# The way into the slots of a soft mixture of experts: where two softmax subtractions are done

## The chip, the cores and the metric

The kernel runs on one core of a Trainium2 chip, as one launch. The metric is the device time of that launch in microseconds. TensorE (PE in the profile) multiplies matrices into PSUM; VectorE (DVE), ScalarE (ACT) and GpSimd (POOL) work on SBUF; SyncE (SP) issues transfers. Each engine runs its own list of instructions in order, and the lists wait for each other through semaphores.

## The reference

Four layers run one after the other; each adds a mixer times a gated feed-forward part to x. The change is in the feed-forward part of the third layer, a soft mixture of 64 experts with 32 slots each:

```python
logits = (einsum('tzd,ed->tze', x, phi_w) + phi_b).reshape(t, z, n, p)   # t z = 2048 tokens, n = 64, p = 32
D = softmax(logits, axis=3)        # over the slots of an expert: dispatch weights
C = softmax(logits, axis=2)        # over the experts of a slot: combine weights
X_tilde = einsum('tznp,tzd->npd', D, x)
X_tilde = clip(X_tilde, -33000.0, 65000.0)
...
Y = einsum('tznp,npH->tzH', C, Y_tilde)
```

Both softmaxes subtract a maximum first: D the maximum of each expert's 32 slots (64 maxima a token), C the maximum of each slot over 64 experts (32 maxima a token).

## The kernel before

`soft_slots` (L2480) runs the third layer's feed-forward part in stages, and its first one, `slots_in`, makes logits, dispatch weights, the slots' inputs and the unnormalised combine weights. It handles the 2048 tokens in 16 blocks of 128 tokens, one token a partition, 2048 logits a token in the free dimension, stored expert by expert (32 slots of an expert side by side, so a slot's 64 values lie 32 apart). All orders are written out by hand, one list an engine; n is the block.

- **TensorE**: `logits(n+2)` (L2574, four chunks of 512 columns, each a bias product at L2579 and a product at L2581), `turn(n)` (16 transposes of the combining exponentials, L2590), every fourth block `turn_factor` (L2605), `add_slots(n)` (four products with the dispatch weights, L2597). The transposes wait for `e2_ready`, `add_slots` for `disp_ready`.
- **ScalarE**: two stores of logits (L2639), `exp_combine(n)` (L2647, over all 2048 columns, after `d2_ready`), two more stores, four stores of turned blocks (L2655), `exp_dispatch(n+1)` (L2643, after `d1_ready`).
- **VectorE**: sum of the dispatch exponentials per expert (L2715) and its reciprocal (L2717); then for block n+1 the slot maxima (L2702) and the dispatch subtraction (L2706); the expert maxima of block n+2 (L2696); last, after `half_ready`, the sum per slot (L2726), every fourth block with a reciprocal (L2729).
- **GpSimd**: the dispatch weights, exponential times reciprocal (L2746); the half-sum of the combining exponentials (L2753, 1024 columns plus 1024 columns); the combining subtraction of block n+1 in place (`shift`, L2740).

`logit` has a ring of four buffers; `disp`, `m1`, `m2` and `r1` have two. SyncE spills each turned block to `combine` in DRAM and waits for all spills at the stage's end. After the stage's last block VectorE clips the slots' inputs out of PSUM (L2732), and the next stage begins.

Of the kernel before, what the change touches and what calls it, by code (L numbers as in the profile page):

```python
# [27 lines left out]
ALU = mybir.AluOpType  # L28
ACT = mybir.ActivationFunctionType
AX = mybir.AxisListType  # L30

P = 128
# [6 lines left out]
BLK = TOK // P  # L39
# [18 lines left out]
SLOTS, PS = 2048, 32  # L58
NX = SLOTS // PS
# [2444 lines left out]
def slots_in(core, phi, factor, slots):  # L2504
# [14 lines left out]
    RING, BANKS, SLOT_BANK = 4, 4, 4  # L2519
    HALF_W = SLOTS // 2  # L2520
    logit, disp = area.take(RING, SLOTS), area.take(2, SLOTS)
# [10 lines left out]
        core.sem(f"sin_{n}") for n in (  # L2532
            "turned_x", "xt", "logit", "logit_stored", "m1", "m2", "d1", "d2", "e1", "e2", "s1", "r1", "disp", "slot", "half",
            "s2", "r2", "wide", "wide_turned", "factor", "turned", "turned_stored", "clipped"))
    spilled = [core.sem(f"sin_spilled{n}") for n in range(2)]
    by_expert = lambda a: a.rearrange("p (n k) -> p n k", k=PS)
    by_slot = lambda a: a.rearrange("p (n k) -> p k n", k=PS)
    per_expert = lambda v: v.unsqueeze(2).broadcast_to([P, NX, PS])
    per_slot = lambda v: v.unsqueeze(1).broadcast_to([P, NX, PS])
    part = lambda c: slice(c * 512, (c + 1) * 512)  # L2540


# [10 lines left out]
    with nc.Block() as block:  # L2553

        @block.sync
        def _(sp):
            sp.dma_start(bias, core.dram["phi_parts"]).then_inc(bias_loaded, 16)
            for m in range(BLK):
                sp.wait_ge(turned_stored, (m + 1) * NC)
                sp.dma_start(core.dram["combine"][m], stage[:, m % 2]).then_inc(spilled[m % 2], 16)  # L2560
            for n in range(2):
                sp.wait_ge(spilled[n], 16 * BLK // 2)
# [63 lines left out]
        @block.scalar  # L2626
        def _(act):
            def store_x(c):
                act.wait_ge(turned_x, c + 1)
                act.activation(xt[:, c * TW:(c + 1) * TW], ps[:, banks_of["x", c + 1], :], ACT.Copy).then_inc(xt_ready, 1)  # L2630

            def store(m, parts=range(NC)):
                for c in parts:
                    n = m * NC + c + 1
                    act.wait_ge(logit_ready, n)
                    if c == 0 and m >= RING:
                        act.wait_ge(turned, (m - RING + 1) * NC)
                        act.wait_ge(half_ready, m - RING + 1)
                    act.activation(logit[:, m % RING, part(c)], ps[:, banks_of["logit", n], :], ACT.Copy).then_inc(logit_stored, 1)  # L2639

            def exp_dispatch(m):
                act.wait_ge(d1_ready, m + 1)
                act.activation(disp[:, m % 2], disp[:, m % 2], ACT.Exp).then_inc(e1_ready, 1)  # L2643

            def exp_combine(n):
                act.wait_ge(d2_ready, n + 1)
                act.activation(logit[:, n % RING], logit[:, n % RING], ACT.Exp).then_inc(e2_ready, 1)  # L2647

            def store_turned(n):
                if n >= 2:  # L2650
                    act.wait_ge(spilled[n % 2], 16 * (n // 2))
                for c in range(NC):
                    k = n * NC + c + 1
                    act.wait_ge(turned, k)
                    act.activation(stage[:, n % 2, part(c)], ps[:, banks_of["turned", k], :], ACT.Copy).then_inc(turned_stored, 1)  # L2655

            def widen(q):
                act.wait_ge(r2_ready, q + 1)
                if q >= 1:
                    act.wait_ge(wide_turned, q)  # L2660
                act.activation(wide.rearrange("p b (a k) -> p b a k", k=PS), s2[:, q % 2].unsqueeze(2).broadcast_to([P, TB, P // PS, PS]),
                               ACT.Copy).then_inc(wide_ready, 1)

            def store_factor(q):
                act.wait_ge(wide_turned, q + 1)
                act.activation(factor[:, q * TW:(q + 1) * TW], ps[:, banks_of["factor", q + 1], :], ACT.Copy).then_inc(factor_ready, 1)

            store_x(0)
            store(0)
            store(1)  # L2670
            for c in range(1, TURNS):
                store_x(c)
            exp_dispatch(0)
            for n in range(BLK):
                if n + 2 < BLK:
                    store(n + 2, range(NC // 2))
                exp_combine(n)
                if n + 2 < BLK:
                    store(n + 2, range(NC // 2, NC))
                if n % TB == 0 and n > 0:  # L2680
                    widen(n // TB - 1)
                store_turned(n)
                if n % TB == 0 and n > 0:
                    store_factor(n // TB - 1)
                if n + 1 < BLK:
                    exp_dispatch(n + 1)
            widen(TURNS - 1)
            store_factor(TURNS - 1)

        @block.vector  # L2690
        def _(dve):
            def expert_maxima(m):
                dve.wait_ge(logit_stored, (m + 1) * NC)
                if m >= 2:
                    dve.wait_ge(d1_ready, m - 1)
                dve.tensor_reduce(m1[:, m % 2], by_expert(logit[:, m % RING]), AX.X, ALU.max).then_inc(m1_ready, 1)  # L2696

            def slot_maxima(m):
                a = logit[:, m % RING]
                if m >= 2:  # L2700
                    dve.wait_ge(d2_ready, m - 1)
                dve.tensor_reduce(m2[:, m % 2], by_slot(a), AX.X, ALU.max).then_inc(m2_ready, 1)  # L2702
                dve.wait_ge(m1_ready, m + 1)
                if m >= 2:
                    dve.wait_ge(slot_added, m - 1)
                dve.tensor_tensor(by_expert(disp[:, m % 2]), by_expert(a), per_expert(m1[:, m % 2]), ALU.subtract).then_inc(d1_ready, 1)  # L2706

            expert_maxima(0)
            slot_maxima(0)
            expert_maxima(1)  # L2710
            for n in range(BLK):
                dve.wait_ge(e1_ready, n + 1)
                if n >= 2:
                    dve.wait_ge(disp_ready, n - 1)
                dve.tensor_reduce(r1[:, n % 2], by_expert(disp[:, n % 2]), AX.X, ALU.add).then_inc(s1_ready, 1)  # L2715
                dve.wait_ge(s1_ready, n + 1)
                dve.reciprocal(r1[:, n % 2], r1[:, n % 2]).then_inc(r1_ready, 1)  # L2717
                if n + 1 < BLK:
                    slot_maxima(n + 1)
                if n + 2 < BLK:  # L2720
                    expert_maxima(n + 2)
                q = n // TB
                dve.wait_ge(half_ready, n + 1)
                if n % TB == 0 and q >= 2:
                    dve.wait_ge(wide_ready, q - 1)
                dve.tensor_reduce(s2[:, q % 2, n % TB], by_slot(ts), AX.X, ALU.add).then_inc(s2_ready, 1)  # L2726
                if n % TB == TB - 1:
                    dve.wait_ge(s2_ready, n + 1)
                    dve.reciprocal(s2[:, q % 2], s2[:, q % 2]).then_inc(r2_ready, 1)  # L2729
            dve.wait_ge(slot_added, BLK)  # L2730
            for c in range(NC):
                dve.tensor_scalar(slots[:, part(c)], ps[:, SLOT_BANK + c, :], -33000.0, 65000.0, ALU.max, ALU.min).then_inc(clipped, 1)  # L2732

        @block.gpsimd
        def _(pool):
            def shift(m):
                pool.wait_ge(m2_ready, m + 1)
                pool.wait_ge(d1_ready, m + 1)
                a = by_expert(logit[:, m % RING])
                pool.tensor_tensor(a, a, per_slot(m2[:, m % 2]), ALU.subtract).then_inc(d2_ready, 1)  # L2740

            shift(0)
            for n in range(BLK):
                pool.wait_ge(r1_ready, n + 1)
                a = by_expert(disp[:, n % 2])
                pool.tensor_tensor(a, a, per_expert(r1[:, n % 2]), ALU.mult).then_inc(disp_ready, 1)  # L2746
                pool.wait_ge(e2_ready, n + 1)
                if n + 1 < BLK:
                    pool.wait_ge(d1_ready, n + 2)
                if n >= 1:  # L2750
                    pool.wait_ge(s2_ready, n)
                e = logit[:, n % RING]
                pool.tensor_tensor(ts, e[:, 0:HALF_W], e[:, HALF_W:SLOTS], ALU.add).then_inc(half_ready, 1)  # L2753
                if n + 1 < BLK:
                    shift(n + 1)


# [505 lines left out]
```

## Time and profile before

| what | us |
|---|---|
| median of three runs | 1510.09 |
| lowest and highest of them | 1506.75 and 1514.77 |
| profiled execution | 1505.61 |
| its span, first to last instruction | 1503.9 |
| busy: TensorE / VectorE / GpSimd / ScalarE | 1152.6 / 879.7 / 652.9 / 587.1 |
| stage `slots_in` (985.76 to 1218.45) | 232.69 |

The busy figures are sums over stages with different limits, so they do not say what bounds this stage. The windows of the stage, and the order of time on each engine in one block, do. In timeline rows a number in square brackets is the time that the engine was idle before the instruction, and the arrow names what ended it.

### The profile page before, as it was taken

How to read it: one execution, taken by the hardware profiler on the slowest of the kernel's cores; microseconds unless marked ns; L12 is line 12 of the kernel's file. 1: busy time of each engine (PE TensorE's matmuls, PEld its weight loads, DVE VectorE, ACT ScalarE, POOL GpSimd, SP SyncE). 2: the span in 40 equal slices, each digit the busy share in tenths (PEclk: the TensorE clock that was granted, in tenths of full speed). 3: DMA queues.
4: the chain of work that ended last, by engine and by line, in shares of the span. 5: the costliest groups of instructions: out<-in, count | busy, mean ns of one | idle time of the engine just before them, and what ended most of it. 6: DMA issues, size and time to landing. Idle time of an engine off the chain costs nothing. (4 is left out here: it accounts for less than half of the span.)

```text
span 1503.9 us, 22057 instructions
## 1 busy us (share of the span) xinstructions
PE 1152.6 (77%) x8512; PEld 766.6 (51%) x8512; DVE 879.7 (58%) x1503; ACT 587.1 (39%) x1160; POOL 652.9 (43%) x632
## 2 busy tenths in 40 slices
PE   4135779995589687778899999689888658878865
PEld 3013647883466377644555555334333337645654
DVE  2775962333576411137787877369999949446222
ACT  3004112322168444332455555556656540235221
POOL 0016631331337156616355555237877727100562
PEclk9557999998589899979999999889999889968997
DMA  4901003002001155422100000001122228100342
GB/s 163 381 36 46 1 1 80 27 27 65 0 5 54 44 170 181 133 58 99 43 3 2 3 3 2 1 18 79 71 84 84 84 85 348 53 6 6 97 134 95
DMA packets 49579, 107.96 MB, mean 72 GB/s; under 512 B 6147, under 2 KB 35715, under 8 KB 44326
## 3 DMA queue, kind: packets, MB, share of 16 engines
q1 hardware_dynamic: 38838, 74.65, 14.0%
q0 software_dynamic: 10640, 31.93, 6.3%
q8 instruction: 68, 1.11, 0.3%
q14 instruction: 33, 0.27, 0.1%
HBM read 75.92 MB, written 40.32 MB: 77 GB/s over the span
## 5 line engine op out<-in xcount | busy, mean ns | idle before, releaser
L497 POOL DMA_INDIRECT slots<-work,slot_of x80 | 78.6, 983 | 194.6 <-SPq L1384 102.2
L2256 DVE TENSOR_REDUCE work<-banks 128x3 f32<-128x384 f32 x256 | 124.4, 550 | 52.7 <-PE banks L2145 52.7
L2213 ACT ACTIVATE work<-banks 128x384 f32<-128x384 f32 x256 | 104.9, 496 | 98.1 <-PE banks L2168 98.1
L2301 POOL TENSOR_SCALAR_AFFINE_SELECT work<-work 128x512 f32<-128x512 f32 x128 | 78.8, 640 | 63.2 <-ACT work L2213 63.2
L1537 PE MATMUL banks<-work 128*128 128x256 f32 x296 | 76.6, 404 | 38.3 <-DMA work<-in_l_rows,work 37.8
L1625 POOL DMA_INDIRECT choice_out<-work x74 | 72.0, 972 | 43.4 <-DVE work L1601 23.2
L1537 PEld LDWEIGHTS banks<-work 128*128 128x128 f32 x296 | 56.2, 200 | 51.1 <-issue 33.5
L1334 DVE TENSOR_TENSOR work<-work,banks 128x384 f32<-128x384 f32 x64 | 31.2, 488 | 86.7 <-PE banks L1269 74.6
L2740 POOL TENSOR_TENSOR work<-work 128x2048 f32<-128x2048 f32 x16 | 72.5, 4534 | 21.7 <-DVE work L2706 21.7
L1346 POOL DMA_INDIRECT choice_out<-work x40 | 38.5, 963 | 91.9 <-DVE work L1326 82.1
L2581 PE MATMUL banks<-big_a,xn 128*128 128x512 f32 x128 | 72.0, 645 | 0.0
L2590 PE MATMUL banks<-const,work 128*128 128x128 f32 x256 | 40.8, 327 | 36.0 <-ACT work L2647 36.0
L2285 POOL TENSOR_TENSOR work<-big_b,const 128x256 f32<-128x256 f32 x64 | 42.7, 672 | 57.6 <-PE banks L2168 57.6
L2131 PE MATMUL banks<-masked_bf,ident_bf 128*128 128x256 bf16 x256 | 55.0, 283 | 15.0 <-POOL work L2285 6.1
L1598 DVE TENSOR_TENSOR work<-banks,work 128x256 f32<-128x256 f32 x23 | 9.8, 425 | 96.4 <-PE banks L1545 96.4
L1899 DVE TENSOR_TENSOR work<-work,const 128x512 f32<-128x512 f32 x64 | 41.9, 697 | 34.4 <-ACT work L1845 34.4
L2746 POOL TENSOR_TENSOR work<-work 128x2048 f32<-128x2048 f32 x16 | 58.4, 3650 | 8.3 <-DVE work L2717 8.3
L2590 PEld LDWEIGHTS banks<-const,work 128*128 128x128 f32 x256 | 36.6, 172 | 49.0 <-ACT work L2647 49.0
L2597 PE MATMUL banks<-work,big_a 128*128 128x512 f32 x128 | 60.3, 615 | 1.1 <-POOL work L2746 0.6
L1845 ACT ACTIVATE work<-banks 128x384 f32<-128x384 f32 x128 | 53.3, 531 | 19.3 <-PE banks L1770 19.0
L1545 PEld LDWEIGHTS banks<-work 128*128 128x128 f32 x480 | 59.7, 193 | 2.1
L2181 PE MATMUL banks<-work 128*32 128x256 f32 (+1 forms) x1024 | 55.5, 335 | 6.0 <-POOL work L2301 5.7
(474 smaller groups left out, 2997.2 us busy)
## 6 DMA issues: line engine op xcount, KB each, us to landing
combine<-big_b SPq DMA_DIRECT2D x16, 1024.0 KB, 3.8
big_a<-combine SPq DMA_DIRECT2D x12, 1024.0 KB, 7.0
work<-choice_out SPq DMA_DIRECT2D x20, 256.0 KB, 4.4
work<-slots SPq DMA_DIRECT2D x37, 130.0 KB, 3.0
big_a<-in_expert_w SPq DMA_DIRECT2D x1, 4096.0 KB, 14.3
big_b<-combine SPq DMA_DIRECT2D x4, 1024.0 KB, 6.9
slots<-in_empty SPq DMA_DIRECT2D x1, 2990.0 KB, 29.3
slots<-in_empty SPq DMA_DIRECT2D x1, 2600.0 KB, 11.3
```

The source lines that it names most:

```text
L497: return pool.indirect_dma_start(core.dram[f"slots{layer}"], bass.IndirectOffsetOnAxis(ap=core.slot_of[:, n:n + 1], axis=0), core.rows_sen ...
L1537: pe.matmul(pair(m)[:, h, :], lhsT=w1[:, m % RING, h, :], rhs=x_t[:, m % 2, :], start=True, stop=True).then_inc(in_ready, 1)
L1545: mm = pe.matmul(ps[:, OUT_BANK + m % 2, s * D:(s + 1) * D], lhsT=hid[:, m % 2, at:at + P], rhs=w2[:, m % RING, h, :], start=(h == 0 and s ...
L1625: pool.indirect_dma_start(choice_out, bass.IndirectOffsetOnAxis(ap=to, axis=0), y[:, m % LONG, s * D:(s + 1) * D], None).then_inc(y_sent[m ...
L2213: act.activation(pt[:, w % P_RING, g, :], ps[:, banks_of["turned", n], 0:W3], ACT.Exp).then_inc(exp_ready, 1)
L2256: dve.tensor_reduce(m[:, j, g, :], ps[:, banks_of["score", n], 0:W3].rearrange("p (a k) -> p a k", a=3), AX.X, ALU.max, negate=True).then_ ...
L2301: ins = pool.affine_select(a, a, [[0, GROUPS], [1, P]], ALU.is_ge, 0.0, base=0, channel_multiplier=-1)
L2581: pe.matmul(ps[:, bank, :], lhsT=core.xn[:, m * P:(m + 1) * P], rhs=phi[:, part(c)], start=False, stop=True).then_inc(logit_ready, 1)
L2590: mm = pe.transpose(ps[:, bank, b * P:(b + 1) * P], logit[:, n % RING, at:at + P], core.c("ident"))
L2597: mm = pe.matmul(ps[:, SLOT_BANK + c, :], lhsT=xt[:, n * P:(n + 1) * P], rhs=disp[:, n % 2, part(c)], start=(n == 0), stop=(n == BLK - 1), ...
L2740: pool.tensor_tensor(a, a, per_slot(m2[:, m % 2]), ALU.subtract).then_inc(d2_ready, 1)
L2746: pool.tensor_tensor(a, a, per_expert(r1[:, n % 2]), ALU.mult).then_inc(disp_ready, 1)
```

## The change

VectorE now subtracts the expert maxima for the first 32 experts only, and GpSimd (`rest`) for the other 32, after VectorE's half. The slot maxima are stored negated. GpSimd's `shift` adds them for the first 16 slots of every expert only; the other 16 slots get theirs as the bias of 16 exponentials on ScalarE, one for each slot, over 64 values that lie 32 apart. `exp_dispatch` waits for both halves, the half-sum of a block comes after `rest` of the next block, and `m2` is kept until the exponentials have read it.

```diff
+    rest_ready = core.sem("sin_rest")
...
-    per_slot = lambda v: v.unsqueeze(1).broadcast_to([P, NX, PS])
+    PLAIN, BY_DVE = PS // 2, NX // 2
...
             def exp_dispatch(m):
                 act.wait_ge(d1_ready, m + 1)
+                act.wait_ge(rest_ready, m + 1)
                 act.activation(disp[:, m % 2], disp[:, m % 2], ACT.Exp).then_inc(e1_ready, 1)
 
             def exp_combine(n):
                 act.wait_ge(d2_ready, n + 1)
-                act.activation(logit[:, n % RING], logit[:, n % RING], ACT.Exp).then_inc(e2_ready, 1)
+                a = by_slot(logit[:, n % RING])
+                for k in range(PLAIN, PS):
+                    act.activation(a[:, k, :], a[:, k, :], ACT.Exp, bias=m2[:, n % 2, k:k + 1])
+                plain = by_expert(logit[:, n % RING])[:, :, 0:PLAIN]
+                act.activation(plain, plain, ACT.Exp).then_inc(e2_ready, 1)
...
                 if m >= 2:
                     dve.wait_ge(d1_ready, m - 1)
+                    dve.wait_ge(rest_ready, m - 1)
                 dve.tensor_reduce(m1[:, m % 2], by_expert(logit[:, m % RING]), AX.X, ALU.max).then_inc(m1_ready, 1)
...
                 if m >= 2:
-                    dve.wait_ge(d2_ready, m - 1)
-                dve.tensor_reduce(m2[:, m % 2], by_slot(a), AX.X, ALU.max).then_inc(m2_ready, 1)
+                    dve.wait_ge(e2_ready, m - 1)
+                dve.tensor_reduce(m2[:, m % 2], by_slot(a), AX.X, ALU.max, negate=True).then_inc(m2_ready, 1)
...
-                dve.tensor_tensor(by_expert(disp[:, m % 2]), by_expert(a), per_expert(m1[:, m % 2]), ALU.subtract).then_inc(d1_ready, 1)
+                dve.tensor_tensor(by_expert(disp[:, m % 2])[:, 0:BY_DVE], by_expert(a)[:, 0:BY_DVE],
+                                  m1[:, m % 2, 0:BY_DVE].unsqueeze(2).broadcast_to([P, BY_DVE, PS]), ALU.subtract).then_inc(d1_ready, 1)
...
+            def rest(m):
+                pool.wait_ge(d1_ready, m + 1)
+                pool.tensor_tensor(by_expert(disp[:, m % 2])[:, BY_DVE:NX], by_expert(logit[:, m % RING])[:, BY_DVE:NX],
+                                   m1[:, m % 2, BY_DVE:NX].unsqueeze(2).broadcast_to([P, NX - BY_DVE, PS]), ALU.subtract).then_inc(rest_ready, 1)
...
             def shift(m):
                 pool.wait_ge(m2_ready, m + 1)
-                pool.wait_ge(d1_ready, m + 1)
-                a = by_expert(logit[:, m % RING])
-                pool.tensor_tensor(a, a, per_slot(m2[:, m % 2]), ALU.subtract).then_inc(d2_ready, 1)
+                a = by_expert(logit[:, m % RING])[:, :, 0:PLAIN]
+                pool.tensor_tensor(a, a, m2[:, m % 2, 0:PLAIN].unsqueeze(1).broadcast_to([P, NX, PLAIN]), ALU.add).then_inc(d2_ready, 1)
...
+            rest(0)
+            pool.wait_ge(rest_ready, 1)
             shift(0)
             for n in range(BLK):
                 pool.wait_ge(r1_ready, n + 1)
                 a = by_expert(disp[:, n % 2])
                 pool.tensor_tensor(a, a, per_expert(r1[:, n % 2]), ALU.mult).then_inc(disp_ready, 1)
+                if n + 1 < BLK:
+                    rest(n + 1)
                 pool.wait_ge(e2_ready, n + 1)
-                if n + 1 < BLK:
-                    pool.wait_ge(d1_ready, n + 2)
                 if n >= 1:
                     pool.wait_ge(s2_ready, n)
                 e = logit[:, n % RING]
                 pool.tensor_tensor(ts, e[:, 0:HALF_W], e[:, HALF_W:SLOTS], ALU.add).then_inc(half_ready, 1)
                 if n + 1 < BLK:
+                    pool.wait_ge(rest_ready, n + 2)
                     shift(n + 1)
```

How the lists of instructions change is shown at two places. First GpSimd from the stage's start on, before (L2740 the combining subtraction, L2746 the dispatch weights, L2753 the half-sum):

```order
L2740 TENSOR_TENSOR work<-work 128x2048
L2746 TENSOR_TENSOR work<-work 128x2048
L2753 TENSOR_TENSOR work<-work 128x1024
L2740 TENSOR_TENSOR work<-work 128x2048
L2746 TENSOR_TENSOR work<-work 128x2048
L2753 TENSOR_TENSOR work<-work 128x1024
```

One block is three instructions, and the half-sum follows the dispatch weights directly. The same place on GpSimd after the change (L2746 is `rest`, L2752 the halved `shift`, L2760 the dispatch weights, L2767 the half-sum):

```order
L2746 TENSOR_TENSOR work<-work 128x1024
L2752 TENSOR_TENSOR work<-work 128x64x16
L2760 TENSOR_TENSOR work<-work 128x2048
L2746 TENSOR_TENSOR work<-work 128x1024
L2767 TENSOR_TENSOR work<-work 128x1024
L2752 TENSOR_TENSOR work<-work 128x64x16
L2760 TENSOR_TENSOR work<-work 128x2048
L2746 TENSOR_TENSOR work<-work 128x1024
```

A subtraction of 1024 columns now stands ahead of the half-sum in every block, and the combining subtraction covers 64 runs of 16 columns. Second, ScalarE from one dispatch exponential to the next, before (L2639 stores of logits, L2643 dispatch exponential, L2647 combining exponential, L2655 stores of turned blocks):

```order
L2643 ACTIVATE work<-work 128x2048
L2639 ACTIVATE work<-banks 128x512 x2
L2647 ACTIVATE work<-work 128x2048
L2639 ACTIVATE work<-banks 128x512 x2
L2655 ACTIVATE big_b<-banks 128x512 x4
L2643 ACTIVATE work<-work 128x2048
```

One combining exponential stands between the two pairs of stores. The same place on ScalarE after the change (L2640, L2645, L2651 with L2653, and L2661 in the same roles):

```order
L2645 ACTIVATE work<-work 128x2048
L2640 ACTIVATE work<-banks 128x512 x2
L2651 ACTIVATE work<-work 128x64 x16
L2653 ACTIVATE work<-work 128x64x16
L2640 ACTIVATE work<-banks 128x512 x2
L2661 ACTIVATE big_b<-banks 128x512 x4
L2645 ACTIVATE work<-work 128x2048
```

The one combining exponential has become 16 over 64 columns each and one over 64 runs of 16, at the same place between the stores of logits.

## Rows read from the trace of the kernel before

**Rows 1.** Windows, all engines: the span and four blocks (busy us, instructions, clock).

```profile
span 1503.9 us, 22057 instructions
...
1060.24:1113.71 53.47, 46.68 (x148) 20.67 (x148) 51.95 (x27) 33.07 (x43) 42.05 (x12) 0.97 0.19 79
```

**Rows 2.** Timeline, VectorE, one block: start, us, line, shapes, [idle <- releaser].

```profile
1030.27 2.27 DVE L2715 TENSOR_REDUCE work<-work 128x64 f32<-128x2048 f32 x1
...
1033.05 3.67 DVE L2702 TENSOR_REDUCE work<-work 128x32 f32<-128x2048 f32 x1
1036.62 2.39 DVE L2706 TENSOR_TENSOR work<-work 128x2048 f32<-128x2048 f32 x1
1038.93 2.27 DVE L2696 TENSOR_REDUCE work<-work 128x64 f32<-128x2048 f32 x1
1041.55 1.93 DVE L2726 TENSOR_REDUCE work<-work 128x32 f32<-128x1024 f32 x1 [0.35 <-POOL work L2753]
1043.40 2.27 DVE L2715 TENSOR_REDUCE work<-work 128x64 f32<-128x2048 f32 x1
```

**Rows 3.** Timeline, GpSimd, the same block.

```profile
1033.21 3.65 POOL L2746 TENSOR_TENSOR work<-work 128x2048 f32<-128x2048 f32 x1 [0.35 <-DVE work L2717]
1039.14 2.38 POOL L2753 TENSOR_TENSOR work<-work 128x1024 f32<-128x1024 f32 x1 [2.28 <-DVE work L2706]
1041.47 4.54 POOL L2740 TENSOR_TENSOR work<-work 128x2048 f32<-128x2048 f32 x1
```

**Rows 4.** Timeline, TensorE, then ScalarE, from one turn to the next.

```profile
1048.01 1.97 PE L2590 MATMUL banks<-const,work 128*128 128x128 f32 x16 [0.66 <-ACT work L2647]
1050.04 3.70 PE L2597 MATMUL banks<-work,big_a 128*128 128x512 f32 x8
...
1061.12 1.97 PE L2590 MATMUL banks<-const,work 128*128 128x128 f32 x16 [1.89 <-ACT work L2647]
...
1048.82 2.06 ACT L2655 ACTIVATE big_b<-banks 128x512 f32<-128x512 f32 x4
...
1056.53 0.60 ACT L2639 ACTIVATE work<-banks 128x512 f32<-128x512 f32 x1 [0.78 <-PE banks L2581]
1059.16 1.91 ACT L2647 ACTIVATE work<-work 128x2048 f32<-128x2048 f32 x1 [2.04 <-POOL work L2740]
```

**Rows 5.** Timeline, TensorE, slowed turns after waits of different length.

```profile
1034.86 3.57 PE L2590 MATMUL banks<-const,work 128*128 128x128 f32 x16 [1.89 <-ACT work L2647]
1038.26 3.60 PE L2597 MATMUL banks<-work,big_a 128*128 128x512 f32 x8
...
1168.06 3.53 PE L2590 MATMUL banks<-const,work 128*128 128x128 f32 x16 [1.90 <-ACT work L2647]
...
1195.28 3.57 PE L2590 MATMUL banks<-const,work 128*128 128x128 f32 x16 [7.36 <-ACT work L2647]
```

**Rows 6.** Windows, all engines, 2 us of a turn: granted clock after POOL.

```profile
1034.86:1036.86 2.00, 2.00 (x10) 2.00 (x11) 2.00 (x2) 1.51 (x3) 2.00 (x1) 0.50 0.00 0
1048.01:1050.01 2.00, 1.97 (x16) 1.73 (x16) 2.00 (x2) 2.00 (x5) 1.98 (x1) 1.00 0.00 0
```

**Rows 7.** Groups by line and form, ScalarE: busy us, mean ns of one.

```profile
L2425 ACT ACTIVATE work<-work 128x1024 f32<-128x1024 f32 x4 | 4.2, 1057 | 0.1
L2416 ACT ACTIVATE work<-work 128x32 f32<-128x32 f32 x1 | 0.2, 229 | 4.1 <-DVE work L2369 4.1
...
L2000 ACT ACTIVATE work<-banks,small 128x512 f32<-128x512 f32 x16 | 11.0, 687 | 24.3 <-PE banks L1979 24.3
L2219 ACT ACTIVATE work<-banks 128x512 f32<-128x512 f32 x16 | 9.6, 597 | 16.1 <-PE banks L2181 16.1
```

**Rows 8.** Timeline, start of the stage, VectorE and ScalarE.

```profile
999.61 2.27 DVE L2706 TENSOR_TENSOR work<-work 128x2048 f32<-128x2048 f32 x1
...
1006.60 1.91 ACT L2647 ACTIVATE work<-work 128x2048 f32<-128x2048 f32 x1 [1.80 <-POOL work L2740]
```

## The prediction

> **What bounds the kernel now.** I read the stage by stage windows first, then the timeline of one block on each engine. The profiled execution is one span of 1503.9 us [rows 1], 1505.61 us with what lies around it; the change touches only the stage `slots_in`, 16 blocks of 128 tokens. Four blocks take 53.47 us, of which VectorE is busy 51.95 [rows 1]: 13.37 us a block, with almost no gap on VectorE. TensorE (46.68), GpSimd (42.05) and ScalarE (33.07) have room in the sum, but sums do not decide here: two rings do.
>
> *Ring A, VectorE and GpSimd.* In [rows 2] follow one block: sum of the dispatch exponentials at 1030.27, slot maxima at 1033.05, subtraction at 1036.62, expert maxima at 1038.93, the half-sums' reduction at 1041.55, next block's sum at 1043.40: 13.13 us (every fourth block a further reciprocal, hence 13.37). In [rows 3] GpSimd waits 2.28 us for the subtraction, starts the half-sum 0.13 us after it (1039.14), ends at 1041.52, and VectorE, after a wait of only 0.35 us, reduces it. So the half-sum is hidden behind the expert maxima (2.27 us) up to 0.35 us.
>
> *Ring B, TensorE and ScalarE.* TensorE's order is turn(n), add_slots(n), logits(n+3), turn(n+1); ScalarE's is: two stores of logits(n+3), then the combining exponentials of n+1, which release turn(n+1). In [rows 4] the turn starts at 1048.01 and the second of these stores at 1056.53: 8.52 us. Add the store's pitch of 0.49 us (four stores in 2.06 us, one alone 0.60) and 0.05 us from the end of the exponentials (1059.16 + 1.91) to the next turn (1061.12): 9.06 us without the exponentials, 10.97 us with their 1.91. This ring has 2.2 us to spare; the exponentials wait 2.04 us for GpSimd and TensorE 1.89 us for them.
>
> **The change, part by part.**
>
> 1. *VectorE subtracts half.* 2.39 us for 2048 columns [rows 2]. The two reductions by slot there (3.67 for 2048, 1.93 for 1024) leave a fixed 0.19, so the half costs (2.39 - 0.19) / 2 + 0.19 = 1.29: ring A loses 1.10 us. Bounds of the half: 1.20 (2.39 halved) to 1.29.
>
> 2. *GpSimd's `rest`.* It is issued after a wait on VectorE's half, so the halves run one after the other. GpSimd's nearest row is the product with the same broadcast, 3.65 for 2048 columns; from 2.38 for 1024 and 4.54 for 2048 [rows 3] its fixed part is 0.22, so rest is (3.65 - 0.22) / 2 + 0.22 = 1.93, bounds 1.83 (plain half) and 2.38 (two full operands). Behind it in GpSimd's queue stands the half-sum, and VectorE waits for that. The half-sum was hidden by the expert maxima; now rest and half-sum together, 1.93 - 0.05 + 2.38 = 4.26 us, stand against 2.27. Ring A: 13.13 - 1.10 + 1.88 = 13.91 us. **VectorE works less and waits about 2.2 us instead of 0.35 us.**
>
> 3. *Exponentials.* The dispatch exponentials now wait for rest too; behind them are ScalarE's stores and the combining exponentials. In ring A they need 0.1 + 1.91 us after rest, while half-sum and reduction take 4.3: hidden by some 2 us. The combining exponentials become 16 activations over 64 columns, 32 values apart, with a bias column, and one over the other half. Price: 229 ns for 128x32 and 1057 for 128x1024 [rows 7] give 256 ns for 64 columns; a bias column adds 687 - 597 = 90 ns [rows 7]; back to back 0.113 us overlap (0.60 - 0.49): a pitch of 0.233 us. No row of ScalarE reads 32 values apart. VectorE's do, in this very buffer: 3.67 us by slot against 2.27 by expert over 2048 columns [rows 2], 0.68 ns more an element, 44 ns for 64. Bounds: 0 (0.233) to 88 ns, if reading and writing both pay (0.321). I take 44, as that is the same access to the same memory: 0.277 us. C = 16 x 0.277 + 1.06 = 5.49 us (4.79 to 6.20) against 1.91. The Trainium skill, "SBUF — State Buffer", section "Door 1: The DMA port swizzle", says that each access which crosses to a new 16-byte line pays, so that fp32 may stride by 4 values for free; VectorE's rows agree, and by it the charge belongs in C, and the time is the forecast's. The Trainium skill, "ScalarE: Activation LUTs", section "What ACT_TABLE_LOAD costs", gives one element a cycle and about 93 ns for a bias column for every function; the 90 ns of the row agrees, and by it C would be the 4.8 us of R1, and the time R1's.
>    Ring B at full clock: 9.06 + 5.49 = **14.55 us, more than ring A**.
>
> 4. *TensorE's clock.* TensorE ends a block's logits at 1061.12 - 1.89, 11.22 us after the turn's start, so it would stand idle 14.55 - 11.22 = 3.33 us before each turn instead of 1.89. [rows 5, 6] show what follows such idling: after 1.89 us the turn at 1034.86 ran at a granted clock of 0.50, the 1.2 GHz level, and took 3.40 us to the next matmuls instead of 2.03. Of nine turns after a wait of 1.88 to 1.90 us (the first and last are shown) three were slowed; after 7.36 us it was slow again. At 3.33 us I take three in four, bounds a third and all: 0.75 x 1.37 = 1.03 us. The factor's four transposes every fourth block add 4 x 0.127 / 4 = 0.13. Ring B: **15.71 us a block**.
>
> 5. *GpSimd's shift* shrinks from 4.54 to about 2.38 us. It sits behind the half-sum and releases the combining exponentials; they then start behind ScalarE's store, so the gain is the wait of 2.04 us in [rows 4], already out of ring B.
>
> 6. *The rest at nothing.* The negated maximum reads and writes what it did. VectorE's slot maxima now wait for the exponentials of block n-1, and the expert maxima for the rest two blocks back: both over 10 us earlier. No DMA is added; GpSimd issues none in this stage, and SP's queue waits for the same stores.
>
> **Sum.** Start: VectorE's first subtraction at 999.61 [rows 8] plus 1.29, 0.13, 1.93 of rest, 1.91 of dispatch exponentials, two stores (0.98) and C put the first combining exponentials' end at 1011.3 instead of 1006.60 + 1.91 = 1008.5: +2.8 us. Ring B links blocks 0 to 13 (13 links; later blocks have no logits in between): 13 x (15.71 - 13.37) = +30.4. The last two blocks I carry unchanged: a shift 2.2 us shorter against exponentials 3.6 longer, less what ring A had saved up. Together +33 us: 1505.6 + 33 = 1539. The shown runs have a median of 1510.09, 4.5 us above the profiled one, within their spread (1506.75 to 1514.77); I put the forecast at **1540 us**. With the stride charge, the clock's bounds and half of the second stride charge give 1531 to 1548, the forecast's own range.
>
> **Rivals.**
>
> *R1: the stride costs ScalarE nothing.* C = 4.79, ring B 13.85 + 0.13 at full clock, beside ring A's 13.91 + 0.23 = 14.14. Idle 2.6 us, half the turns slow: 14.67, so 13 x 1.30 = 17 plus 2 at the start: +19, about 1524 us; with every turn at full clock ring A alone, 15 x 0.78 + 1.0 + 0.7 = +13, 1519; with all slow 1533. For it: ScalarE is not VectorE, and short rows have time to hide a read. Against it: the 0.68 ns.
>
> *R2: reading and writing both pay, and every turn is slow.* C = 6.20: ring B 15.26 + 1.37 + 0.13 = 16.76, +44 and 3.5 at the start: 1553 us.
>
> *R3: not slower.* GpSimd runs as fast as VectorE when VectorE stands idle beside it: every GpSimd row here ran beside a VectorE instruction. At the 1.29 us that VectorE takes for 1024 columns each of rest and half-sum, ring A falls to 12.2. It decides when the pair takes under 3.5 us instead of 4.26; but ring B must then also stay under 13.37, so C under 4.2 (0.195 an activation), with the turns at full clock. Together about 1506 us. Against it: both halves are needed, and the product starts in [rows 3] under reductions that read one operand only, so it was hardly held up.
>
> **How the numbers follow.** Forecast (stride charge on one side) 0.50, R1 0.36, R2 0.08, R3 0.06. A measurement of this kernel can tell about 0.5% (7.5 us) from no change. R3 gives same 0.04 and faster 0.02; of R1 the edge near 1519 gives same another 0.02. The range holds forecast and R1 and reaches to R2: 1517 to 1554 us.
>
> **What would show it.** In the profile after: (a) VectorE's wait before the 128x1024 reduction grows from 0.35 to about 2 us or more, if ring A is near; (b) rest 1.9 us, VectorE's half 1.25 to 1.3; (c) the 16 short activations start 0.28 us apart (R1: 0.23; R2: 0.32); (d) the combining exponentials are no longer released by GpSimd but follow a store; TensorE idles over 3 us before most turns, and most of these show the 1.2 GHz level; (e) four blocks take 62 to 64 us (R1: 56 to 59). Wrong it would be if four blocks stayed near 53.5, or if ScalarE waited for GpSimd's shift as before.

## The result, and the profile after

| | us | ratio to before (95% interval) |
|---|---|---|
| before, median of 4 runs | 1509.05 | |
| changed kernel, median of 4 runs (1555.91 to 1561.06) | 1556.47 | 1.0306 (1.0268 to 1.0344) |

The change costs 47 us. The forecast was 1540, its range ended at 1554. The profiled execution of the changed kernel (1561.06 us) is the slowest of its four, that of before (1505.61) is quicker than all of its four, so the two traces differ by 55.5 us, and the account below is of these 55.5.

Windows of the changed kernel (columns as in [rows 1] and [rows 6]): the span, four blocks, and 2 us each of a turn and of the products after it.

```profile
span 1559.4 us, 22344 instructions
...
1055.55:1124.17 68.62, 54.28 (x150) 27.64 (x149) 48.12 (x25) 48.94 (x106) 41.02 (x16) 0.80 0.15 61
1032.20:1034.20 2.00, 2.00 (x10) 2.00 (x11) 1.06 (x1) 1.50 (x3) 1.98 (x1) 0.50 0.00 0
1035.67:1037.67 2.00, 2.00 (x4) 0.97 (x4) 1.61 (x1) 1.76 (x2) 1.26 (x1) 0.50 0.18 74
```

Four blocks take 68.6 us instead of 53.5. VectorE works 48.1 us of them instead of 51.95 and has become idle. The granted clock (the column before the last two) is 0.50, the 1.2 GHz level, in the turn and in the beginning of the products behind it.

VectorE in one block, the counterpart of [rows 2]; after the number in brackets, what ended the wait:

```profile
1038.34 2.29 DVE L2723 TENSOR_REDUCE work<-work 128x64 f32<-128x2048 f32 x1 [1.06 <-ACT work L2645]
...
1041.13 3.64 DVE L2709 TENSOR_REDUCE work<-work 128x32 f32<-128x2048 f32 x1
1044.70 1.32 DVE L2713 TENSOR_TENSOR work<-work 128x1024 f32<-128x1024 f32 x1
1050.35 2.29 DVE L2703 TENSOR_REDUCE work<-work 128x64 f32<-128x2048 f32 x1 [4.33 <-ACT work L2640]
1052.55 1.95 DVE L2734 TENSOR_REDUCE work<-work 128x32 f32<-128x1024 f32 x1
1055.55 2.29 DVE L2723 TENSOR_REDUCE work<-work 128x64 f32<-128x2048 f32 x1 [1.04 <-ACT work L2645]
```

17.2 us a block instead of 13.13. The half subtraction is shorter (1.32), but VectorE waits 4.33 us for ScalarE's stores of logits and 1.04 for the dispatch exponentials. GpSimd is not what ends its waits. GpSimd itself, counterpart of [rows 3]:

```profile
1046.10 1.91 POOL L2746 TENSOR_TENSOR work<-work 128x1024 f32<-128x1024 f32 x1 [1.16 <-DVE work L2713]
1049.43 2.36 POOL L2767 TENSOR_TENSOR work<-work 128x1024 f32<-128x1024 f32 x1 [1.42 <-ACT work L2653]
1051.74 2.38 POOL L2752 TENSOR_TENSOR work<-work 128x1024 f32<-128x1024 f32 x1
```

`rest` (L2746) takes 1.91 us and the shift (L2752) 2.38, both as estimated; but the half-sum waits for the combining exponentials (L2653), not for `rest`. So ring A has room. VectorE stood idle all through this `rest` (1046.02 to 1050.35 in the rows above), and it still took 1.91 us. Ring B, counterpart of [rows 4], TensorE first and then ScalarE:

```profile
1032.20 3.68 PE L2591 MATMUL banks<-const,work 128*128 128x128 f32 x16 [3.61 <-ACT work L2653]
1035.67 4.67 PE L2598 MATMUL banks<-work,big_a 128*128 128x512 f32 x8
...
1049.41 3.68 PE L2591 MATMUL banks<-const,work 128*128 128x128 f32 x16 [3.58 <-ACT work L2653]
...
1043.12 0.60 ACT L2640 ACTIVATE work<-banks 128x512 f32<-128x512 f32 x1 [0.78 <-PE banks L2582]
1043.61 4.80 ACT L2651 ACTIVATE work<-work 128x64 f32<-128x64 f32 x16
1048.29 1.06 ACT L2653 ACTIVATE work<-work 128x1024 f32<-128x1024 f32 x1
```

From one turn to the next: 1032.20 to the second store at 1043.12 is 10.92 us, the store's pitch 0.49, the exponentials 5.74 (1043.61 to 1048.29 + 1.06), 0.06 to the turn: 17.21. Every step of this ring follows the one before it without a gap, and TensorE's only wait, 3.58 us, is for the exponentials. This block is one of the longer ones; the mean over the links follows.

Ends of the 13 links (blocks 0 to 13) on TensorE, first in the changed kernel, then in the kernel before:

```profile
1014.78 3.67 PE L2591 MATMUL banks<-const,work 128*128 128x128 f32 x16 [6.03 <-ACT work L2653]
...
1237.79 3.68 PE L2591 MATMUL banks<-const,work 128*128 128x128 f32 x16 [3.62 <-ACT work L2653]
```

```profile
1008.57 3.68 PE L2590 MATMUL banks<-const,work 128*128 128x128 f32 x16 [3.14 <-ACT work L2647]
...
1182.13 1.97 PE L2590 MATMUL banks<-const,work 128*128 128x128 f32 x16 [1.19 <-ACT work L2647]
```

223.0 us instead of 173.6, so 17.15 a link instead of 13.35: **+49.4 of the 55.5 us**. The stage's start, from the issue of its first transfer to turn 0, grew by 5.0 (22.8 to 27.8), of which 2.1 is TensorE's clock in the first logits, before anything that changed: 0.52 from 989.23 to 993.64, against 1.00 at the same place in the trace of before. Every other trace taken here has such slow first logits; that of before is the exception, so these 2.1 us are no cost of the change. Blocks 13 to 15 take 26.3 in both, and the end 1.0 more.

### The profile page after: what moved, and what is told of

Same layout as the page of the kernel before. It is cut to its first block and busy times, and to the rows that moved or that the text cites. A ratio compares the mean times of both kernels' runs of the same rounds, so it can differ in the third digit from the quotient of the medians.

```text
span 1559.4 us, 22344 instructions
## 1 busy us (share of the span) xinstructions
PE 1182.7 (76%) x8512; PEld 794.5 (51%) x8512; DVE 865.3 (55%) x1503; ACT 650.0 (42%) x1416; POOL 650.4 (42%) x648
## 5 line engine op out<-in xcount | busy, mean ns | idle before, releaser
L2591 PE MATMUL banks<-const,work 128*128 128x128 f32 x256 | 58.7, 423 | 64.3 <-ACT work L2653 64.3
L2591 PEld LDWEIGHTS banks<-const,work 128*128 128x128 f32 x256 | 52.4, 226 | 77.5 <-ACT work L2653 77.5
L2760 POOL TENSOR_TENSOR work<-work 128x2048 f32<-128x2048 f32 x16 | 58.3, 3644 | 66.8 <-DVE work L2725 66.8
L1537 PEld LDWEIGHTS banks<-work 128*128 128x128 f32 x296 | 57.2, 204 | 50.3 <-issue 29.4
L2651 ACT ACTIVATE work<-work 128x64 f32<-128x64 f32 x256 | 76.9, 398 | 2.7 <-POOL work L2752 2.7
L2703 DVE TENSOR_REDUCE work<-work 128x64 f32<-128x2048 f32 x16 | 36.6, 2285 | 64.2 <-ACT work L2640 64.2
L2598 PE MATMUL banks<-work,big_a 128*128 128x512 f32 x128 | 69.9, 697 | 0.0
L2640 ACT ACTIVATE work<-banks 128x512 f32<-128x512 f32 x64 | 36.2, 591 | 60.5 <-PE banks L2582 60.5
```

The lines of the kernel that those rows point to most:

```text
L1537: pe.matmul(pair(m)[:, h, :], lhsT=w1[:, m % RING, h, :], rhs=x_t[:, m % 2, :], start=True, stop=True).then_inc(in_ready, 1)
L2591: mm = pe.transpose(ps[:, bank, b * P:(b + 1) * P], logit[:, n % RING, at:at + P], core.c("ident"))
L2598: mm = pe.matmul(ps[:, SLOT_BANK + c, :], lhsT=xt[:, n * P:(n + 1) * P], rhs=disp[:, n % 2, part(c)], start=(n == 0), stop=(n == BLK - 1), ...
L2651: act.activation(a[:, k, :], a[:, k, :], ACT.Exp, bias=m2[:, n % 2, k:k + 1])
```

## The experiments

The table gives, besides the median times, the time on VectorE from the first to the last sum of the dispatch exponentials (15 blocks, read from the starts of these reductions in each timeline). The kernel before has 199.7, the changed kernel 249.6. The times are medians of several runs and the blocks come from one execution, so small differences of the two need not agree.

| kernel | us (before, same chip) | ratio (95%) | 15 blocks, us |
|---|---|---|---|
| rest_only | 1522.5 (1511.7) | 1.0081 (1.0046 to 1.0115) | 210.8 |
| bias_only | 1557.5 (1511.7) | 1.0310 (1.0267 to 1.0353) | 245.7 |
| contig | 1522.5 (1511.7) | 1.0074 (1.0049 to 1.0099) | 217.0 |
| fill3 | 1532.5 (1511.7) | 1.0133 (1.0080 to 1.0187) | 218.6 |
| half_first | 1515.6 (1509.9) | 1.0056 (1.0031 to 1.0081) | 207.3 |
| before_fill | 1510.9 (1509.9) | 1.0017 (0.9991 to 1.0043) | 199.7 |
| early_rest | 1503.9 (1509.9) | 0.9961 (0.9935 to 0.9988) | 189.6 |
| early_nofill | 1505.5 (1510.7) | 0.9951 (0.9923 to 0.9979) | 190.1 |
| early_nobias | 1508.7 (1510.7) | 0.9985 (0.9958 to 1.0012) | 199.2 |

**One half of the change alone: rest_only.** Against the changed kernel:

```diff
-                for k in range(PLAIN, PS):
-                    act.activation(a[:, k, :], a[:, k, :], ACT.Exp, bias=m2[:, n % 2, k:k + 1])
...
+                act.activation(logit[:, n % RING], logit[:, n % RING], ACT.Exp).then_inc(e2_ready, 1)
...
-                a = by_expert(logit[:, m % RING])[:, :, 0:PLAIN]
+                a = by_expert(logit[:, m % RING])
```

> The split subtraction alone; the combining exponentials and GpSimd's shift are whole again. Theory (two rings): ring B is back at 11 us at full clock and at most 13.4 with a slow turn, so ring A decides, 13.9 us a block, with VectorE waiting about 2.1 us before the 128x1024 reduction; four blocks 56 to 57 us, about +13 us on the kernel before, 1520 to 1524. Rival (only the short exponentials matter): no change from the kernel before, four blocks 53.5. Rival (GpSimd's queue is the cause of the whole loss): most of the 47 us, over 1540.

VectorE in one block of it:

```profile
1034.11 2.27 DVE L2719 TENSOR_REDUCE work<-work 128x64 f32<-128x2048 f32 x1
...
1040.48 1.29 DVE L2709 TENSOR_TENSOR work<-work 128x1024 f32<-128x1024 f32 x1
1041.69 2.27 DVE L2699 TENSOR_REDUCE work<-work 128x64 f32<-128x2048 f32 x1
1046.10 1.97 DVE L2730 TENSOR_REDUCE work<-work 128x32 f32<-128x1024 f32 x1 [2.14 <-POOL work L2763]
1047.99 2.27 DVE L2719 TENSOR_REDUCE work<-work 128x64 f32<-128x2048 f32 x1
```

13.88 us (1034.11 to 1047.99) against 13.91 estimated; the wait for the half-sum, 2.14 us, and the half subtraction, 1.29, are the terms of ring A. The loss of 11 us is the one that this ring predicts.

**The other half alone: bias_only.** VectorE subtracts all columns, `rest` is gone:

```diff
-            def rest(m):
-                pool.wait_ge(d1_ready, m + 1)
...
-                dve.tensor_tensor(by_expert(disp[:, m % 2])[:, 0:BY_DVE], by_expert(a)[:, 0:BY_DVE],
...
+                dve.tensor_tensor(by_expert(disp[:, m % 2]), by_expert(a), per_expert(m1[:, m % 2]), ALU.subtract).then_inc(d1_ready, 1)
```

> The short exponentials with a bias alone; VectorE subtracts all columns of the dispatch logits, GpSimd has no rest. Theory: ring B of TensorE and ScalarE binds alone, 17 us a block as in the changed kernel, four blocks 68 to 69 us, 1550 to 1558. Rival (rest and half-sum in GpSimd's queue are the cause): near the kernel before, under 1520.

Two turns of it on TensorE:

```profile
1047.89 3.67 PE L2590 MATMUL banks<-const,work 128*128 128x128 f32 x16 [3.58 <-ACT work L2651]
...
1064.81 3.68 PE L2590 MATMUL banks<-const,work 128*128 128x128 f32 x16 [3.58 <-ACT work L2651]
```

16.9 us a block, and the time of the whole change. The two losses do not add: ring A's 11 us lie inside ring B's 47.

**Columns side by side: contig.**

```diff
-                a = by_slot(logit[:, n % RING])
+                a = logit[:, n % RING]
                 for k in range(PLAIN, PS):
-                    act.activation(a[:, k, :], a[:, k, :], ACT.Exp, bias=m2[:, n % 2, k:k + 1])
+                    run = a[:, k * NX:(k + 1) * NX]
+                    act.activation(run, run, ACT.Exp, bias=m2[:, n % 2, k:k + 1])
...
```

The one long exponential and GpSimd's shift likewise take the first 1024 columns side by side. This kernel leaves out that each column gets its own slot's maximum, so its output is another one, and only its times are of use.

> The changed kernel with the 16 short exponentials over 64 columns side by side instead of 32 values apart (other columns get other maxima, so the output differs; number, size and bias of the instructions stay). Theory (the stride costs ScalarE about 55 ns an activation): pitch 0.235 us instead of 0.295, the exponentials take 4.8 us instead of 5.8, TensorE idles 2.6 us instead of 3.6; four blocks 64 to 66 us if every turn stays slow, 57 to 62 if part of them is at full clock again; 1527 to 1545 in all. Rival (the bias column or the number of instructions makes the price, not the stride): pitch stays 0.29 and the time within 4 us of the changed kernel.

Two of its turns on TensorE, then its short exponentials (L2652) on ScalarE:

```profile
1030.99 3.68 PE L2591 MATMUL banks<-const,work 128*128 128x128 f32 x16 [2.70 <-ACT work L2653]
...
1062.53 1.97 PE L2591 MATMUL banks<-const,work 128*128 128x128 f32 x16 [2.70 <-ACT work L2653]
...
1026.07 3.92 ACT L2652 ACTIVATE work<-work 128x64 f32<-128x64 f32 x16
1029.89 1.04 ACT L2653 ACTIVATE work<-work 128x1024 f32<-128x1024 f32 x1
```

Sixteen in 3.92 us, and the whole 4.86 instead of 5.74: the stride, not the number of instructions, is worth 0.9 us a block; the long exponential, 1.04 us, is as long as before. TensorE then waits 2.70 us, and after waits of that length turns ran slow (1030.99), at full clock (1062.53) or in between. This is R1 made real: a link takes 14.73 us (1015.13 to 1206.65, 13 links), R1 said 14.67, and of the 47 us 11 are left; the time lies below the 1527 to 1545 that were expected. A link is 2.4 us shorter than in the changed kernel, of which the exponentials are 0.9; the rest is TensorE's clock.

**Keeping TensorE busy: fill3.**

```diff
                 for c in range(NC):
                     bank = take_bank(pe, "turned", n * NC + c + 1)
+                    if c == 0:
+                        for _ in range(3):
+                            pe.matmul(ps[:, bank, :], lhsT=core.c("ident"), rhs=core.xn[:, 0:512], start=True, stop=True)
+                        pe.wait_ge(e2_ready, n + 1)
```

> The changed kernel with three products of 512 columns more on TensorE ahead of each turn, into the bank that the turn overwrites, while it would idle. Theory (idling before the turn lowers the granted clock, and ring B pays for it): turns at the 2.4 GHz level in about 2.0 us and the products after them in 3.7; ring B 14.9 to 15.2 us, four blocks 60 to 61, some 25 to 30 us less than the changed kernel, 1526 to 1532. Rival (the clock is low for another reason, or does not matter): time as the changed kernel's or longer, since TensorE has more work.

TensorE of it (L2590 the filling products, L2594 the turn, L2601 the products after it):

```profile
1031.27 2.74 PE L2590 MATMUL banks<-xn,const 128*128 128x512 f32 x6
1035.09 1.97 PE L2594 MATMUL banks<-const,work 128*128 128x128 f32 x16 [1.07 <-ACT work L2656]
1036.89 3.60 PE L2601 MATMUL banks<-work,big_a 128*128 128x512 f32 x8
...
1049.63 1.97 PE L2594 MATMUL banks<-const,work 128*128 128x128 f32 x16 [1.07 <-ACT work L2656]
```

The same exponentials, but now the turn takes 1.97 us, its products 3.60, and a block 14.54 us; the granted clock in this turn is 1.00. That this is the 14.55 of the prediction's ring B at full clock is luck in part: the exponentials are the longer ones of the changed kernel, and the turn reaches its products after 1.80 us instead of 2.03. The text above expected 14.9 to 15.2. Doing more work saves some 25 us (47 more than before have become 21), so about half of the change's loss is TensorE's clock.

**The price by itself: micro.** Six runs of 16 exponentials over 64 columns, added ahead of the stage (one execution; its whole time says nothing here):

```diff
+            for k in range(16):
+                ins = act.activation(flat(dst)[:, k, :], by_slot(src)[:, k, :], ACT.Exp, bias=bias[:, k:k + 1])
```

> The kernel before with six runs of 16 exponentials over 64 columns added ahead of the stage, on their own: side by side or 32 values apart in reading, in writing or in both, with and without a bias column. Theory (strided reading costs what it costs VectorE, and a bias column 90 ns): 16 plain ones 2.4 us, with bias 3.9, reading strided 4.7 to 4.9, writing strided 3.9, both 4.8, both without bias 3.2. Rival (strided writing costs as much): writing 4.8 too, both 5.5 or more, and the 62 ns in the changed kernel would then have to be two halves.

ScalarE, in this order: plain; bias; bias, read 32 apart; bias, written 32 apart; bias, both; both without bias.

```profile
990.21 2.44 ACT L2522 ACTIVATE work<-work 128x64 f32<-128x64 f32 x16 [2.60 <-DVE work L2516]
992.69 3.92 ACT L2526 ACTIVATE work<-work 128x64 f32<-128x64 f32 x16
996.64 4.75 ACT L2530 ACTIVATE work<-work 128x64 f32<-128x64 f32 x16
1001.43 3.98 ACT L2534 ACTIVATE work<-work 128x64 f32<-128x64 f32 x16
1005.44 4.75 ACT L2538 ACTIVATE work<-work 128x64 f32<-128x64 f32 x16
1010.22 3.28 ACT L2542 ACTIVATE work<-work 128x64 f32<-128x64 f32 x16
```

A bias column costs (3.92 - 2.44) / 16 = 93 ns, reading 32 apart (4.75 - 3.92) / 16 = 52 ns, writing 32 apart 4 ns, both together 52. Only the reading pays: the forecast's case, with 52 ns for its 44.

**Another order on GpSimd: half_first.** From rest_only:

```diff
                 a = by_expert(disp[:, n % 2])
                 pool.tensor_tensor(a, a, per_expert(r1[:, n % 2]), ALU.mult).then_inc(disp_ready, 1)
-                if n + 1 < BLK:
-                    rest(n + 1)
                 pool.wait_ge(e2_ready, n + 1)
...
                 if n + 1 < BLK:
+                    rest(n + 1)
                     pool.wait_ge(rest_ready, n + 2)
```

> The split subtraction alone, with GpSimd's half-sum ahead of rest instead of behind it. Theory (ring A pays because the half-sum queues behind rest, and nothing else of it matters): ring A is then sums, slot maxima and half subtraction 7.6 us, rest, dispatch exponentials, about 12.8 to 13.1 us a block, four blocks 52 to 53.5, 1504 to 1512, no slower than the kernel before. Rival (VectorE's subtraction of two operands and GpSimd's half-sum hold each other up when they run at the same time): the subtraction takes 1.9 us or more, or the half-sum over 3 us, and the block stays at 13.5 to 14: 1517 to 1523.

VectorE's half subtraction, then GpSimd's half-sum at the same time and its `rest`:

```profile
1054.83 1.28 DVE L2709 TENSOR_TENSOR work<-work 128x1024 f32<-128x1024 f32 x1
...
1054.98 3.34 POOL L2761 TENSOR_TENSOR work<-work 128x1024 f32<-128x1024 f32 x1
1058.28 1.92 POOL L2742 TENSOR_TENSOR work<-work 128x1024 f32<-128x1024 f32 x1
```

The half-sum beside the subtraction takes 3.34 us instead of 2.36: 0.98 longer, about the subtraction's length, which itself stays at 1.28. So the rival's mechanism holds: `rest` starts at 1058.28, the dispatch exponentials come late, and VectorE waits 0.95 us for them. 15 blocks take 207 us, between rest_only and before. The time of 1515.6 lies between the two ranges given above, and its interval overlaps that of rest_only.

**The kernel before with filling products: before_fill.** The edit of fill3 with two products.

> The kernel before with two filling products ahead of each turn. Theory: its turns all run at the 2.4 GHz level, and since ring A bounds it and ring B has 2 us to spare even without that, the time stays within 3 us of the kernel before. Rival (the clock is worth time wherever TensorE works): 5 us or more are saved, one 1.4 us for each of the slow turns.

Fourteen of its sixteen turns run in 1.97 us, the counterparts of those in [rows 5] at 1034.86 and 1168.06 among them, and the time is the same. The clock is worth nothing here, where ring A is the bound.

**A version that beats both: early_rest**, with two variants. From the changed kernel, with one filling product and eight bias slots:

```diff
-    PLAIN, BY_DVE = PS // 2, NX // 2
+    PLAIN, BY_DVE = PS - 8, NX // 2
...
             def rest(m):
-                pool.wait_ge(d1_ready, m + 1)
+                pool.wait_ge(m1_ready, m + 1)
+                if m >= 2:
+                    pool.wait_ge(slot_added, m - 1)
...
             def shift(m):
                 pool.wait_ge(m2_ready, m + 1)
+                pool.wait_ge(d1_ready, m + 1)
...
             for n in range(BLK):
+                if n + 1 < BLK:
+                    rest(n + 1)
                 pool.wait_ge(r1_ready, n + 1)
                 a = by_expert(disp[:, n % 2])
                 pool.tensor_tensor(a, a, per_expert(r1[:, n % 2]), ALU.mult).then_inc(disp_ready, 1)
-                if n + 1 < BLK:
-                    rest(n + 1)
```

> A try for a version that beats both: rest waits for the expert maxima only and runs ahead of the dispatch weights, so beside VectorE's work of the block before; 8 slots instead of 16 get their bias on ScalarE (C about 3.9 us); one filling product ahead of each turn. Theory: ring B 9.06 + 3.9 + 0.13 = 13.1 at full clock, ring A 12.5 to 13.0: four blocks 51.5 to 53.5, 1500 to 1510, at best 0.5% less than the kernel before. Rival (the subtractions on VectorE and the products on GpSimd hold each other up): VectorE's half takes 2 us or more and the time is 1512 or above.

GpSimd of it (`rest` L2751, dispatch weights L2768, half-sum L2773), then two turns on TensorE:

```profile
1050.55 1.93 POOL L2751 TENSOR_TENSOR work<-work 128x1024 f32<-128x1024 f32 x1
1052.56 3.64 POOL L2768 TENSOR_TENSOR work<-work 128x2048 f32<-128x2048 f32 x1
1057.19 2.36 POOL L2773 TENSOR_TENSOR work<-work 128x1024 f32<-128x1024 f32 x1 [0.99 <-ACT work L2656]
...
1069.75 3.29 POOL L2773 TENSOR_TENSOR work<-work 128x1024 f32<-128x1024 f32 x1
...
1044.59 1.96 PE L2594 MATMUL banks<-const,work 128*128 128x128 f32 x16 [0.82 <-ACT work L2656]
...
1057.17 1.97 PE L2594 MATMUL banks<-const,work 128*128 128x128 f32 x16 [0.82 <-ACT work L2656]
```

`rest` now fills GpSimd's gap ahead of the dispatch weights. A block takes 12.58 us on TensorE, and ring B closes it without a gap; 15 blocks take 189.6 us, 10 less than before, in all 0.4% (0.1 to 0.7). The whole stage is only 6.6 us shorter in the traces (226.1 instead of 232.7), since this one starts with slow first logits, which the trace of before does not. Some half-sums still meet the subtraction (3.29). The variants leave out the filling product, and the bias:

> The better version (early_rest) without its filling product. Theory (the product pays by keeping the turn at full clock): TensorE idles 1.7 to 1.8 us before a turn, part of the turns runs at the 1.2 GHz level, and since ring B bounds this version each of them lengthens a block by up to 1.4 us; four blocks 51 to 54, 0 to 12 us more than early_rest. Rival (its ring A bounds it, the product is idle): same time as early_rest within 2 us.

> The better version without any bias on ScalarE: GpSimd shifts all 32 slots again, one combining exponential. Theory (in that version GpSimd's list becomes the bound, and the 8 bias columns relieve it): GpSimd 1.93 + 3.65 + 3.3 + 4.53 = 13.4 us a block without a gap, four blocks 53.5 to 54.5, 1508 to 1513, no gain over the kernel before. Rival (the bias brings nothing, the earlier rest is the whole gain): four blocks 50 to 51.5, as early_rest, 1500 to 1506.

Without the product TensorE waits about 1.76 us before a turn and only one of the thirteen turns of blocks 1 to 13 is slow; time and blocks are the same within 2 us. So the slow turns that the theory counted on hardly came, and the product can go. Without the bias GpSimd has no gap; the last row is VectorE's half subtraction in the same block:

```profile
1043.23 3.64 POOL L2764 TENSOR_TENSOR work<-work 128x2048 f32<-128x2048 f32 x1
1046.84 3.35 POOL L2769 TENSOR_TENSOR work<-work 128x1024 f32<-128x1024 f32 x1
1050.14 4.54 POOL L2754 TENSOR_TENSOR work<-work 128x2048 f32<-128x2048 f32 x1
1054.64 1.91 POOL L2747 TENSOR_TENSOR work<-work 128x1024 f32<-128x1024 f32 x1
...
1045.21 2.74 DVE L2712 TENSOR_TENSOR work<-work 128x1024 f32<-128x1024 f32 x1
```

13.3 us a block (the next dispatch weights start at 1056.51), as in the kernel before. VectorE's half starts while GpSimd forms the dispatch weights, takes 2.74 us instead of 1.29 and ends 1.1 us after them, and the half-sum behind it takes 3.35: here the two engines hold each other up both ways, as early_rest's rival had it. So the early `rest` alone gains nothing that these runs can tell; with eight bias slots, which relieve GpSimd, it does. Eight bias slots without the early `rest` were not run, so that both are needed is shown for one side only.

## Why the prediction missed

- **Ring B becomes the bound: held.** bias_only has the whole loss, and nothing in its ring waits but TensorE for the exponentials.
- **Ring A, 13.91 us: held**, 13.88 in rest_only. R3 falls with it, and with the `rest` of 1.91 us beside an idle VectorE in the changed kernel.
- **The exponentials, 5.49 us: 0.25 short.** The stride's charge was placed on the right side (reading) but is 52 ns, and the pitch in the changed kernel 0.293 us (1043.61 to 1048.29 for 16). The Trainium skill, "SBUF — State Buffer", section "Door 1: The DMA port swizzle", has access to a new 16-byte line pay; ScalarE's reads agree with 52 ns for 64 elements, its writes with 4 ns do not, and there the measurement decides.
- **TensorE's clock, 1.03 us a block: this step failed.** It was priced as three in four turns slow, at 1.37 us each. The runs show 2.40 in the block above (10.92 instead of 8.52) and about 2.1 in the mean of the 13 links (1.4 for the turn, 0.7 for the products behind it). All turns were slow, after waits of 3.57 to 3.62 us. And the price was taken from the turn at 1034.86 [rows 5], whose products ran at full speed; in the changed kernel the 1.2 GHz level reached into the products of every link, which took 4.07 to 4.84 us instead of 3.70. The trace of before held such a case in its first turn, 3.14 us idle, which I had not read. It also held the opposite, the turn at 1195.28 [rows 5] after 7.36 us. The products behind these two turns:

```profile
1012.03 4.72 PE L2597 MATMUL banks<-work,big_a 128*128 128x512 f32 x8
...
1198.68 3.60 PE L2597 MATMUL banks<-work,big_a 128*128 128x512 f32 x8
```

So the length of the wait alone does not say how far the low clock reaches; what does is left open here.
- **The sum.** 13 x (17.15 - 15.71) = 18.7 us more than forecast for the links, and 2.1 for the slow first logits, make most of what parts 1539 from the profiled 1561; four blocks took 68.6 us instead of 62 to 64. The other 2.9 us at the start were forecast as 2.8.
- **R1 and R2.** R1's blocks came out where its condition was made (contig). R2 comes near the time, with 1553, by luck: it is right that every turn is slow, but writing 32 apart costs 4 ns, so its exponentials of 6.20 us are 0.46 too long, and the slow products, 0.7 us, are not in it.

## What to carry to other kernels

Before an instruction is made longer, close the ring that it lies in over all engines: ScalarE was idle for 38% of the four blocks in [rows 1], and its ring had 2.2 us to spare, yet 3.8 us more on it cost 3.8 us a block, because the lower clock took about as much as the ring had had to spare. If the ring leaves TensorE waiting longer, price what its work after the wait costs at the 1.2 GHz level, all of it and not only the first group, by the slowest such group in the trace. Work that is split to a second engine should run beside the first part: give the second part a wait on what it reads, not on the first part. Then look whether the instructions that now meet become longer.

## What the hardware showed

- ScalarE pays 52 ns an activation for reading 64 values 32 apart and 4 ns for writing them so; with both it is 52 (micro).
- After 3.57 to 3.62 us of idling every turn of the changed kernel ran at the 1.2 GHz level (3.67 or 3.68 us instead of 1.97); after 2.70 seven of thirteen were slow in whole or in part (contig), after about 1.76 one in thirteen (early_nofill). The length of the wait is not all: one turn after 3.12 us ran at full clock (early_nofill, 1016.55). Useless products that kept TensorE busy saved some 25 us (fill3).
- A GpSimd sum of two operands that meets a VectorE subtraction of two takes 0.98 us longer (half_first, 3.34 instead of 2.36). Where the subtraction starts well before a GpSimd instruction of two operands ends (1.7 us before it in the block of early_nobias above), VectorE's grows too: about 2.74 us instead of 1.29 in twelve of the sixteen blocks there, once 4.13 in early_nofill (1041.76). The extra time stands in the instruction's own length and not as idle time before it.
